# Heads copied at the end of the product's last slot, the first residual on GpSimd, and three neighbours moved by a slot

**Trace summary.** One profiled execution on the slowest core, in us unless ns is written; L12 is line 12 of the kernel. 1 busy time (PEld: TensorE's weight loads), 2 busy tenths in 40 slices (PEclk: granted clock), 3 DMA queues, 4 the chain that ended last, 5 costly groups with the idle time before them and its releaser, 6 DMA issues.

```text
span 2269.9 us, 35106 instructions
## 1 busy us (share of the span) xinstructions
PE 2070.3 (91%) x11934; PEld 1314.9 (58%) x12025; DVE 1884.1 (83%) x3584; ACT 1666.5 (73%) x3271; POOL 390.5 (17%) x1160
## 2 busy tenths in 40 slices
PE   3788899989999999998999999998999999999975
PEld 1455566656666666665666666565666666666632
DVE  4888888888888888888888888888888888888733
ACT  3787887777777777778777787777777777777621
POOL 0000121121121122111122111111111111221221
PEclk9999999999999999999999999999999999999976
DMA  2798877776777777776687777776577777767700
GB/s 64 142 171 157 153 142 144 143 134 112 135 144 144 142 144 138 144 140 121 124 147 137 147 138 146 145 144 131 111 128 142 138 138 139 141 131 142 134 10 14
DMA packets 1083030, 297.43 MB, mean 131 GB/s; under 512 B 1068140, under 2 KB 1070540, under 8 KB 1082852
## 3 DMA queue, kind: packets, MB, share of 16 engines
q1 hardware_dynamic: 1080224, 293.94, 68.5%
q10 hardware_dynamic: 2628, 1.24, 0.2%
HBM read 18.28 MB, written 8.39 MB: 12 GB/s over the span
## 4 chain that ended last, share of the span: by engine, by line
PE 55%; DVE 20%; ACT 15%; issue 8%; POOL 1%; DMA 1%; SPq 0%; another core or an unknown queue 0%; DVEq 0%; ACTq 0%; POOLq 0%
PE psS L912 16%; DVE probs L658 9%; PE ps L1007 8%; ACT probs L419 6%; PE psO L930 6%; PE psO L932 6%; PE psO L931 6%; PE ps L970 4%; DVE split L668 3%; ACT split L430 3%; PE ps L960 2%; PE ps L1003 2%; ACT xt L445 2%; PE ps L985 1%; PE ps L948 1%
## 5 line engine op out<-in xcount | busy, mean ns | idle before, releaser
L419 ACT ACTIVATE probs<-psS,nb,sc 128x1024 f32<-128x1024 f32 x512 | 615.0, 1201 | 218.4 <-DVE probs L658 215.7
L668 DVE SCALAR_TENSOR_TENSOR split<-probs,weight,split 128x1024 f16<-128x1024 f32 x512 | 679.5, 1327 | 66.6 <-ACT split L430 65.2
L658 DVE TENSOR_SCALAR_CACHE_REDUCE probs<-psS,nsc 128x1024 bf16<-128x1024 f32 x512 | 654.8, 1279 | 58.8 <-PE psS L912 46.1
L430 ACT ACTIVATE split<-probs,weight 128x1024 f16<-128x1024 f32 x512 | 587.2, 1147 | 58.7 <-DVE weight L681 57.8
L930 PE MATMUL psO<-turned_p,vh 128*128 128x256 f16 x2048 | 569.6, 278 | 62.2 <-ACT zg L437 61.8
L932 PE MATMUL psO<-turned_p,vl 128*128 128x256 f16 x2048 | 570.8, 279 | 0.0
L931 PE MATMUL psO<-turned_p,vh 128*128 128x256 f16 x2048 | 570.4, 279 | 0.0
L912 PE MATMUL psS<-kh,qh 128*128 128x512 f16 x1024 | 309.1, 384 | 19.0 <-ACT probs L419 14.6
L912 PE MATMUL psS<-kh,ql 128*128 128x512 f16 x1024 | 305.4, 380 | 0.0
L912 PE MATMUL psS<-kl,qh 128*128 128x512 f16 x1024 | 305.3, 380 | 0.0
L930 PEld LDWEIGHTS psO<-turned_p,vh 128*128 128x128 f16 x2048 | 204.0, 100 | 157.2 <-ACT zg L437 75.6
(11 more groups left out here) (168 smaller groups left out, 2399.5 us busy)
## 6 DMA issues: line engine op xcount, KB each, us to landing
h<-x_in SPq DMA_DIRECT2D x32, 256.0 KB, 3.7
turned_p<-split SPq DMA_TRANSPOSE x512, 4.3
tt<-x_in SPq DMA_DIRECT2D x32, 256.0 KB, 3.6
out<-ob SPq DMA_DIRECT2D x32, 256.0 KB, 2.9
ew_s<-expert_w ACTq DMA_DIRECT2D x1, 512.0 KB
wkv_s<-l_wkvT ACTq DMA_DIRECT2D x1, 128.0 KB
bkv_s<-l_bkv_rows ACTq DMA_DIRECT2D x1, 128.0 KB
turned_p<-c_sel ACTq DMA_DIRECT2D x1, 96.0 KB
```

The source lines that it names most:

```text
L419: nc.scalar.activation(probs[:, k % RP, :], bank("scores", k), ACT.Exp, scale=sc[:, :], bias=nb[:, t % 2, g:g + 1], accum_out=rowsum[:, t ...
L430: nc.scalar.activation(split[:, k % RH, 0, :], probs[:, k % RP, :], ACT.Copy, scale=weight[:, t % 2, g:g + 1]).then_inc(high_split, 1)
L658: v.tensor_scalar(probs[:, k % RP, 0:KG // 2].bitcast(bf16), bank("scores", k), nsc[:, :], None, ALU.mult, ALU.min, accum_out=nb[:, t % 2, ...
L668: v.scalar_tensor_tensor(split[:, k % RH, 1, :], probs[:, k % RP, :], weight[:, t % 2, g:g + 1], split[:, k % RH, 0, :], ALU.mult, ALU.sub ...
```

**Old kernel.**

| what | before |
|---|---|
| time, median of 3 (us) | 2270.16 (2268.43 to 2270.41) |
| the profiled execution's own time (us) | 2271.72 |
| its span in the trace (us) | 2269.9 |
| busy TensorE matmul / weight load | 2070.3 us (91%) / 1314.9 us (58%) |
| busy VectorE / ScalarE / GpSimd | 1884.1 us (83%) / 1666.5 us (73%) / 390.5 us (17%) |
| chain that ended last | PE 55%, DVE 20%, ACT 15%, issue 8% |
| mean granted TensorE clock | 0.969 of full speed |
| L318, GpSimd, a 128x512 f32 multiply | 1039 ns |

**Reference program.**

```python
# layer 0: group norm, full attention over the 4096 tokens of an image, residual
h = group_norm(x)
q, k, v = h @ Wq + bq, h @ Wk + bk, h @ Wv + bv
o = softmax(q @ k.T * C ** -0.5) @ v
x = x + (o @ Wo + bo)
# layer 1, on tokens: windowed attention without softmax, then a router and 8 experts
t = to_tokens(x)
t = t + window_attention(layer_norm(t))          # first norm
t = t + top2_of_8_experts(layer_norm(t))         # second norm
```

**Patch.**

- The copy of the heads (copy_heads) comes right behind the exponential of the product's last slot in ScalarE's order, instead of at the beginning of the next slot. It writes the second half of zg instead of the first, and waits for all eight experts of an earlier tile instead of seven; the gate input that waits for the residual is that of e = 1 instead of e = 0.
- The residual of layer 0 runs on GpSimd instead of VectorE.
- The queries of the next tile are projected and stored 7 slots ahead of their first use instead of 6, and VectorE makes their low half behind its side steps instead of ahead of them.
- The second norm's tokens are turned (TensorE) and copied with their sums (ScalarE, ln_sums) at j = 15 instead of 14.

```diff
--- before.py
+++ after.py
@@ -43,7 +43,7 @@
     SETUP_STEPS = 26
     PREP_STEPS = NCH + 23
     GATE_STEPS = 7
-    KEY_LEAD, QUERY_LEAD = 2, 6
+    KEY_LEAD, QUERY_LEAD = 2, 7
     VALUE_SLOT, STAT_SLOT, GROUP_SLOT, NORM_SLOT = 5, 1, 3, 5
 
     ctx = ExitStack()
@@ -128,7 +128,7 @@
         gparts = sb("gparts", [P, 4, P], bf16)
         gT = sb("gT", [P, T], bf16)
         zg = sb("zg", [P, 2, T])
-        osb = zg[:, 0, :]
+        osb = zg[:, 1, :]
         ob = sb("ob", [P, T])
         above, equal = (y[:, i * 4 * E * E:(i + 1) * 4 * E * E].rearrange("p (a n) -> p a n", a=4) for i in range(2))
 
@@ -190,11 +190,12 @@
 
         SCORE_AT = {first_slot(n) + i: (n, i) for n in range(NALL) for i in range(SLOTS)}
         KEY_AT = {first_slot(NCH * b) - KEY_LEAD + g: (b, g) for b in range(B) for g in range(NG)}
-        QUERY_AT = {first_slot(n) - QUERY_LEAD: n for n in range(NALL)}
+        QUERY_AT = {max(0, first_slot(n) - QUERY_LEAD): n for n in range(NALL)}
         VALUE_AT = {first_slot(NCH * b) + VALUE_SLOT + 2 * g: (b, g) for b in range(B) for g in range(NG)}
         PV_AT = {first_slot(n) + PV_START + UNIT * u + s: (n, u, s)
                  for n in range(NALL) for u in range(2) for s in range(UNIT)}
         SIDE_AT = {side_slot(n) + j: (n, j) for n in range(1, NALL + 4) for j in range(SLOTS)}
+        HEADS_AT = {first_slot(n) + PV_START + 2 * UNIT - 1: n for n in range(NALL)}
         RESIDUAL_AT = {first_slot(n) + SIDE_START - 2: n for n in range(NALL)}
         END = side_slot(NALL + 3) + 11
 
@@ -302,6 +303,11 @@
             nc.gpsimd.memset(sel[:, :, :], 0.0).then_inc(consts_made, 1)
             nc.gpsimd.memset(eb_s[:, :], 0.0).then_inc(consts_made, 1)
 
+            def residual(m):
+                pool.wait_ge(heads_copied, m + 1)
+                pool.wait_ge(residual_loaded, 16 * (m + 1))
+                nc.gpsimd.tensor_tensor(tt[:, m % 2, :], osb, tt[:, m % 2, :], ALU.add).then_inc(layer0_out, 1)
+
             def ln_mean(k, m):
                 pool.wait_ge(summed[k], m + 1)
                 nc.gpsimd.tensor_scalar(nmean[k][:, :], tsum[k][:, :], -1.0 / C, None, ALU.mult).then_inc(mean_made[k], 1)
@@ -345,6 +351,8 @@
 
             def side(n, j):
                 if has(n, 1):
+                    if j == 0:
+                        residual(n - 1)
                     if j == 1:
                         ln_mean(0, n - 1)
                     if j == 3:
@@ -433,7 +441,7 @@
             def copy_heads(n):
                 act.wait_ge(pv_done, 2 * UNIT * (n + 1))
                 if n >= 4:
-                    act.wait_ge(expert_done, E * (n - 4) + E - 1)
+                    act.wait_ge(expert_done, E * (n - 3))
                 nc.scalar.activation(osb, psO[:, :], ACT.Identity, scale=vsc[:, :], bias=bo_c).then_inc(heads_copied, 1)
 
             def ln_sums(k, m):
@@ -502,7 +510,7 @@
                 if has(n, 2):
                     if j == 12:
                         scale_window(n - 2, min(n, NALL))
-                    if j == 14:
+                    if j == 15:
                         ln_sums(1, n - 2)
                 if has(n, 3):
                     if j == 3:
@@ -519,8 +527,6 @@
             for t in range(NCH):
                 normalise(0, t)
             for slot in range(END):
-                if slot in SIDE_AT and SIDE_AT[slot][1] == 0 and has(SIDE_AT[slot][0], 1):
-                    copy_heads(SIDE_AT[slot][0] - 1)
                 if slot - DELAY in SCORE_AT:
                     split_high(*SCORE_AT[slot - DELAY])
                 if slot in SCORE_AT:
@@ -534,6 +540,8 @@
                     value_high(*VALUE_AT[slot])
                 if slot in QUERY_AT:
                     query_high(QUERY_AT[slot])
+                if slot in HEADS_AT:
+                    copy_heads(HEADS_AT[slot])
                 if slot in NORM_AT:
                     normalise(*NORM_AT[slot])
                 if slot in SIDE_AT:
@@ -681,11 +689,6 @@
                 v.tensor_scalar(weight[:, p, :], rescale[:, p, :], inverse[:, p:p + 1], PTOP, ALU.mult,
                                 ALU.mult).then_inc(weights_made, 1)
 
-            def residual(m):
-                dve.wait_ge(heads_copied, m + 1)
-                dve.wait_ge(residual_loaded, 16 * (m + 1))
-                v.tensor_tensor(tt[:, m % 2, :], osb, tt[:, m % 2, :], ALU.add).then_inc(layer0_out, 1)
-
             def ln_seed(k, m):
                 dve.wait_ge(squared[k], m + 1)
                 s = [rsm[k][:, i, :] for i in range(4)]
@@ -756,7 +759,7 @@
 
             def gate_input(m, e):
                 dve.wait_ge(gate_spread, E * m + e + 1)
-                if e == 0:
+                if e == 1:
                     dve.wait_ge(layer0_out, min(m + 4, NALL))
                 if e >= 2:
                     dve.wait_ge(expert_done, E * m + e - 1)
@@ -770,8 +773,6 @@
                 v.tensor_tensor(ob[:, :], ps1[:, :], t1[:, m % 2, :], ALU.add).then_inc(result_ready, 1)
 
             def side(n, j):
-                if has(n, 1) and j == 0:
-                    residual(n - 1)
                 if has(n, 4):
                     if j < E:
                         gate_input(n - 4, j)
@@ -816,8 +817,6 @@
                     key_low(*KEY_AT[slot])
                 if slot in VALUE_AT:
                     value_low(*VALUE_AT[slot])
-                if slot in QUERY_AT:
-                    query_low(QUERY_AT[slot])
                 if slot in STAT_AT:
                     tile_statistics(*STAT_AT[slot])
                 if slot + 1 in GROUP_AT:
@@ -829,6 +828,8 @@
                     clear_window(GROUP_AT[slot - 1])
                 if slot in SIDE_AT:
                     side(*SIDE_AT[slot])
+                if slot in QUERY_AT:
+                    query_low(QUERY_AT[slot])
 
         @block.tensor
         def _(pe):
```

**Estimate beforehand.** TensorE sets the pace for most of a query tile; at its last slot it waits for ScalarE's heads copy, ending a chain. 2270 less about 29 us, including 3 us for the clock, gives 2241 us, range 2212 to 2266.

**Outcome.** Change in run time: -0.89%.

The changed kernel took 2250.97 us (median of 4, 2245.24 to 2251.91) against 2270.28 us: 19.3 us less, ratio 0.9911, 95% interval 0.9894 to 0.9929. The forecast was 2241 us, 29 us less.

What follows compares the result with a forecast made beforehand.

Steps and rivals of the forecast that it cites:

- The token copies' term: ScalarE's chain ahead of the heads copy: four token copies with sums go behind that copy, taking out 1.12 us a tile.
- The queries' term: Queries one slot sooner, still ahead of the heads copy: save nothing; projection before the last slot's scores, up to 0.4 us delay.
- The shorter wait: TensorE's wait for the heads copy at a tile's last slot: net 0.7 to 1.1 us a tile, 20 to 34 us.
- The clock: TensorE's products after the wait run at the lower clock; a shorter wait gives back 0.1 us a tile, 3 us.
- The residual: Leaves VectorE, 0.69 us a tile, counted as nothing since TensorE sets the pace; over 1 us on GpSimd, hidden.
- The way to the other side: Token copies delay next split and exponential 1.12 us, heads copy gains about 0.6: near 2285 us; slower by over 0.2%: 0.10.

**Why the prediction was right in direction, and its gain half too large.**

**The cause.** The forecast was 29 us less; the changed kernel took 2250.97 us against 2270.28, 19.3 us less. The gain comes from ScalarE's four copies of the second norm's tokens (1.0 us together), which stood in the chain of work ahead of the copy of the heads. TensorE cannot begin the next tile's product before that copy. With only the token copies and the heads copy moved, so that the tokens come behind the heads, the kernel took 2235.4 us, 34.6 us less than before; with everything changed but the token copies at their old place it took 2268.6 us, the time of before. The heads copy's new place by itself measured 2270.1 us: nothing. The gain would have been some 20 us larger, had VectorE's low half of the next queries not moved a slot as well and delayed the heads copy.

**The token copies' term** was forecast at 1.12 us a tile out of the chain. That held: the copies took 1.0 us, and with the token and heads copies moved and nothing else the heads copy began 0.99 us sooner in tiles inside an image (7.57 us instead of 8.56, counted from the exponential of j = 13, the product's last slot but two).

**The queries' term is the step that failed.** The prediction said that the queries, still ahead of the heads copy, save nothing, and allowed up to 0.4 us of delay a tile, 12 us at most over 31 tiles, through TensorE's projection. The cost was larger and came by another engine. VectorE's low half of the queries moved a slot as well, ahead of the maximum that the product's last slot needs; there VectorE idled 0.74 us for ScalarE's high half and then worked 0.66 us more before that maximum. The maximum started 1.28 us later (the median of tiles inside an image), ScalarE idled 0.50 us for it, and the heads copy came 0.38 us sooner instead of 0.99. With the queries put back alone the changed kernel took 2231.0 us. With only VectorE's low half returned to its slot, and the projection left sooner, it took 2227.8 us. So the queries' part cost some 20 us, and TensorE's projection is not what cost it. The two differ by 3 us, and their intervals overlap.

**The shorter wait.** The prediction read the gain as a shorter wait of TensorE for the heads copy. The whole wait grew, from 61.8 us to 66.5, because the product ahead of it ended 1.19 us sooner too. The turning of the tokens had left its way (by itself 1.04 us sooner, with the token and heads copies moved and nothing else), and so had the queries' projection (by itself 0.75 us sooner, with the token copies put back). What sets the tile is the end of the copy. The kernel with the token copies put back shows it sharply: the longest wait of all (78.8 us) at the time of before (2268.6 us). The rival reading, that the product's earlier end is the gain, falls with the same run: the product ended 0.75 us sooner than before and nothing was gained. The prediction also multiplied by 31 tiles where the wait comes 28 times, an error of 3 us at most.

**The clock** was counted at 0.1 us a tile, 3 us. Behind the wait TensorE's granted clock falls to 1.2 GHz for a while in some tiles and stays at 2.4 GHz in others. It fell in 22 of the 28 restarts before and in 17 in the changed kernel. In the kernel before, two neighbouring tiles with the same wait took 65.0 us where it fell and 64.1 us where it did not. Five fewer falls at 0.9 us are some 4 us, an estimate: the term's size was about right for this kernel, but it came whole in a few tiles and not as a tenth in each. Where the heads copy came 0.6 us sooner still, the clock never fell (queries put back) or fell 3 times in 28 (VectorE's low half a slot later). With the queries put back, the stretch of a tile inside an image from the exponential of j = 13 to that of j = 2 was 1.18 us shorter (18.20 us against 19.38): 0.59 us because TensorE restarted sooner, and 0.59 us behind the restart, where the clock was now full. So about half of what the queries' part cost inside an image came by the clock, and 0.1 us a tile is far too small for a kernel in which the heads copy comes early enough. The Trainium skill, page "TensorE: Matmul & The Clock Gate", section "Wait — 56ns, not 53.3ns?", gives the spacing of back-to-back matmuls as columns over 1.2 GHz, or columns over 2.4 GHz plus 2.5 ns; for 256 columns that makes an estimate of 213 and 109 ns. The traces agree: the products start 0.21 to 0.22 us apart where 0.50 was granted and 0.11 us apart where 1.00 was.

**The residual** was counted as nothing. With it put back on VectorE the changed kernel took 2255.6 us, 4.6 us more; the kernel with the token and heads copies moved took 2235.4 us with it on VectorE and 2231.0 on GpSimd (with the copy's other target and wait, too), 4.5 us apart. Each pair's intervals overlap, but both point one way, and the traces show where: in the tiles at an image's boundary, where VectorE has more to do, the step from the first side slot's exponential to the second's is 0.6 us longer in the first pair and 0.8 us in the second. Inside an image the first pair reaches the exponential of j = 2 at the same moment, the second 0.2 us apart. GpSimd's 1.27 us (median) instead of VectorE's 0.69 was hidden, as forecast. The Trainium skill, page "GPSIMD Engine Reference", section "4.1 Engine selection", calls GpSimd about twice as slow on elementwise work with two inputs. The traces agree: 1.27 over 0.69 is 1.8.

**The way to the other side** that the prediction named, token copies pushing the next split and exponential back to about 2285 us, did not happen: ScalarE had waited for VectorE behind the heads copy before, and the exponential of the next slot began 11.07 us behind that of j = 13, against 11.12 before. The other half of that rival, a copy that gains only part of its 1.12 us because VectorE's maximum is late, did happen in its effect: 0.38 us instead of 0.99. The prediction put it down to the maxima as they were; the runs put it down to the queries' low half, since without it the copy gained all of the 0.99 us.

Together, as the runs have it: copy and tokens 34.6 us less, residual about 4.5 less, queries about 20 more: 19 less. The forecast had, in the same terms, 38 us from the copies and the clock (1.12 us in 31 tiles, and 3 us), nothing from the residual, and about 9 us for the queries. The copies' part thus came out near its sum, partly by luck: the chain gave less (0.99 us at 28 waits) and the clock more, 21 falls fewer of 28 with the two copies alone. The queries' part, 20 us instead of 9, is what the forecast missed, and the residual's 4.5 us hid some of it.

**What to carry to other kernels.**

When a step waits at the end of an engine's chain, take out of the chain what nobody needs soon, and then list for each step that you move which *other* engine's in-order list moves with it: a half made on VectorE that waits for ScalarE blocks everything behind it. Judge by when the waited-for step ends, not by how long the waiter waited, since the waiter may only have arrived sooner. And time the parts of a bundled change one by one: here one part cost more than half of what another had earned.

**What the runs showed of the hardware.**

TensorE's granted clock behind a short idle gap was not told by the gap alone. In the kernel before, gaps of 2.10 to 2.11 us were followed by the full clock in three tiles and by a fall to 1.2 GHz in the other tiles with such a gap, at a cost of 0.9 us for a tile (65.0 us against 64.1). Over all eight kernels none of the 84 restarts behind gaps of 1.93 us or less fell, and 106 of the 140 behind gaps of 2.05 to 3.51 us did. What decides between these is left open.

Some of VectorE's operations took longer while GpSimd's residual ran beside them. With the residual on GpSimd, the low halves of the probabilities took VectorE 691.8 us in 512 operations, and 680.3 us with only the residual put back on VectorE. The 31 that ran beside a residual took 1.67 us in the mean, the others 1.33 us; the one below took 2.23 us. So the residual's move took 21.9 us from VectorE and lengthened other work there by over half as much:

```profile
1248.68 1.26 POOL L309 TENSOR_TENSOR tt<-zg,tt 128x512 f32<-128x512 f32 x1 [0.65 <-DMA tt<-x_in]
1248.79 2.23 DVE L676 SCALAR_TENSOR_TENSOR split<-probs,weight,split 128x1024 f16<-128x1024 f32 x1 [1.29 <-ACT split L438]
```
